# A fused four-layer network: head-pair products moved around a norm, expert weights loaded in halves, and one expert in plain float32

**Trace summary.** The page is one execution under the profiler, slowest core; times in us unless marked ns, Lnnn a source line. Parts: engine busy times, 40 slices in busy tenths (PEclk is TensorE's granted clock), DMA queues, the critical chain, the costliest instruction groups (busy, mean ns, idle before and its releaser), DMA issues.

```text
span 451.2 us, 6216 instructions; the slowest of 8 cores (439.4 to 451.2 us)
## 1 busy us (share of the span) xinstructions
PE 371.1 (82%) x1894; PEld 283.1 (63%) x1894; DVE 321.4 (71%) x1255; ACT 201.2 (45%) x467; POOL 172.8 (38%) x185
## 2 busy tenths in 40 slices
PE   6879969999999996897799994675544988788595
PEld 3669847777777763596276993554423767557455
DVE  6791474668768965963796854999999869746652
ACT  2445575556656731341444343215222578257022
POOL 4153121656756841441030400377666835000120
PEclk9999997888888887888699998558566999999888
DMA  8800134444445537000012100020000000000000
GB/s 205 294 2 2 32 93 130 114 117 120 119 101 132 107 125 232 1 1 0 1 48 84 57 1 1 0 58 1 1 0 1 3 1 2 0 1 0 2 0 12
DMA packets 11063, 24.85 MB, mean 55 GB/s; under 512 B 894, under 2 KB 5398, under 8 KB 10775
## 3 DMA queue, kind: packets, MB, share of 16 engines
q1 hardware_dynamic: 11011, 24.45, 19.7%
q10 hardware_dynamic: 20, 0.01, 0.0%
HBM read 23.35 MB, written 1.11 MB: 54 GB/s over the span
## 4 chain that ended last, share of the span: by engine, by line
PE 58%; DVE 27%; ACT 6%; POOL 3%; issue 3%; DMA 2%; SPq 0%; DVEq 0%; POOLq 0%
PE scores L832 9%; PE turned L851 8%; DVE selection L1650 8%; PE result L706 5%; DVE m8b L1643 4%; PE scores L879 4%; PE turned L846 3%; PE scores L659 3%; PE result L921 3%; PE turned L679 3%; PE scores L1022 2%; DVE probabilities L1666 2%; DVE mx L1664 2%; DVE xn L1581 2%; DVE sums L1675 1%
## 5 line engine op out<-in xcount | busy, mean ns | idle before, releaser
L2194 POOL TENSOR_TENSOR w_low<-expert_ring,w_high 128x512 fp32r<-128x512 f32 (+1 forms) x32 | 40.9, 1296 | 55.9 <-ACT w_high L1230 51.7
L1344 ACT ACTIVATE big<-scores,small_weights 128x512 f32<-128x512 f32 x64 | 41.9, 681 | 25.6 <-PE scores L832 24.0
L2119 POOL TENSOR_TENSOR rstd<-ve,minus_half 128x2 f32<-128x2 f32 (+1 forms) x16 | 10.9, 682 | 100.5 <-DVE ve L1574 100.5
L1650 DVE MATCH_REPLACE8 selection<-m8b,selection 128x77 f32<-128x77 f32 x192 | 40.2, 222 | 0.0
L706 PE MATMUL result<-values_X_X,big 128*128 128x128 f32 x260 | 38.9, 306 | 0.7 <-ACT big L1262 0.7
L706 PEld LDWEIGHTS result<-values_X_X,big 128*128 128x128 f32 x260 | 37.2, 221 | 2.4 <-ACT big L1262 1.5
L679 PE MATMUL turned<-ident,probabilities 128*128 128x128 f32 (+2 forms) x130 | 23.9, 310 | 17.6 <-POOL probabilities L2161 8.3
L659 PE MATMUL scores<-keys_X_X,queries 128*128 128x308 f32 x64 | 25.4, 531 | 15.6 <-ACT probabilities L1275 14.4
L2179 POOL TENSOR_TENSOR probabilities<-probabilities,rs 128x616 f32<-128x616 f32 (+1 forms) x20 | 22.2, 1113 | 40.1 <-DVE rs L1679 40.1
L832 PE MATMUL scores<-x_high,w_high 128*128 128x512 f32 x64 | 35.0, 546 | 2.9 <-POOL w_low L2194 2.9
L1262 ACT ACTIVATE big<-turned 128x384 f32<-128x384 f32 (+2 forms) x40 | 20.3, 512 | 35.1 <-PE turned L679 35.1
(11 more groups left out here) (272 smaller groups left out, 956.7 us busy)
## 6 DMA issues: line engine op xcount, KB each, us to landing
expert_ring<-in_experts SPq DMA_DIRECT2D x24, 512.0 KB, 5.0
productsF<-gates_by_row SPq DMA_DIRECT2D x16, 256.0 KB, 5.0
head_weights<-in_heads SPq DMA_DIRECT2D x1, 2048.0 KB, 14.0
head_weights<-in_heads3F SPq DMA_DIRECT2D x1, 2048.0 KB, 11.0
small_weights<-in_small SPq DMA_DIRECT2D x1, 832.0 KB, 8.0
values_by_rows<-values_X_X SPq DMA_DIRECT2D x1, 616.0 KB
values_X_X<-values_by_rows SPq DMA_DIRECT2D x1, 576.0 KB
values_by_rows<-values_X_X SPq DMA_DIRECT2D x1, 308.0 KB
```

Source lines behind the costliest of these rows:

```text
L1344: nc.scalar.activation(big[:, s, (slot_ + f) * SEQ:(slot_ + f + 1) * SEQ], sc[:, s, f % 2, :], ACT.Gelu, bias=bias1(e, f)).then_inc(*a.tic ...
L1650: nc.vector.match_replace(work, m8[:, s, h, :], src, TAKEN).then_inc(*v.tick())
L2194: nc.gpsimd.tensor_tensor(low[:, n % 2, cols], raw(n, part)[:, cols], exact(high[:, n % 2, cols]), ALU.subtract)\
```

**Old kernel.**

| | before |
|---|---|
| time, median of 3 runs | 453.18 us (450.76 to 468.74) |
| the profiled execution: its time | 452.98 us |
| its span, slowest of 8 cores | 451.2 us (439.4 to 451.2) |
| TensorE busy | 371.1 us (82%) |
| VectorE busy | 321.4 us (71%) |
| ScalarE busy | 201.2 us (45%) |
| GpSimd busy | 172.8 us (38%) |
| chain that ended last, by engine | PE 58%, DVE 27%, ACT 6%, POOL 3%, issue 3%, DMA 2% |
| mean granted TensorE clock, core 2 | 0.853 |

**Reference program.**

```python
def _L0_xattn_ref(query, key_in, value, Wq, bq, Wk, bk, Wv, bv, Wo, bo):      # 16 heads of 8
    ...
    attn = jax.nn.softmax(scores, axis=-1)
    ...
    return x @ Wo.T + bo

def _L0_ffn_ref(x, keys, w1, b1, w2, b2, rw, rb):                              # 16 experts, top 4
    E, TOP_K = (16, 4)
    F = 4 * D
    diff = x[:, :, None, :] - keys
    dist2 = jnp.sum(diff * diff, axis=-1)
    logits = -dist2 + jnp.einsum('bld,ed->ble', x, rw) + rb
    topv, topi = jax.lax.top_k(logits, TOP_K)
    w = jax.nn.softmax(topv, axis=-1)
    hidden = jax.nn.gelu(jnp.einsum('bld,efd->blef', x, w1) + b1, approximate=False)
    exp_out = jnp.einsum('blef,edf->bled', hidden, w2) + b2
    sel = jnp.take_along_axis(exp_out, topi[..., None], axis=2)
    fused = jnp.sum(w[..., None] * sel, axis=2)
    return fused

def _L1_xattn_ref(x, context, ln_gamma, ln_beta, w_q, w_kv, w_out, b_out, gate):   # 16 heads of 64
    xn = _layernorm(x, ln_gamma, ln_beta)
    q = (xn @ w_q).reshape(B, SQ, NUM_HEADS, DIM_HEAD)
    kv = context @ w_kv
    ...
    out = out @ w_out + b_out
    return out * jnp.tanh(gate[0])
...
x = x + _L0_xattn_ref(_layernorm(x, axis=-1), ctx_1024, ctx_1024, ...)
x = x + _L0_ffn_ref(_layernorm(x, axis=-1), ...)
x = x + _L1_xattn_ref(_layernorm(x, axis=-1), ctx_1024, ...)
x = x + _L1_ffn_ref(_layernorm(x, axis=-1), ...)          # 8 experts, each takes its 128 best tokens
x = x + _L2_xattn_ref(...); x = x + _L2_ffn_ref(...); x = x + _L3_xattn_ref(...); x = x + _L3_ffn_ref(...)
```

**Modification.** Three things. First, the head pairs of the second attention are issued later: parts 0 and 1 at the start of F0a (before and behind the turning of the normed tokens), part 2 within the first steps of F0; their intermediate lies in another buffer and part 2 uses other PSUM banks. ScalarE's four first weight roundings move into X0's last steps as a block. Second, an expert's weights come in two transfers, the first layer's half once the older expert's first-layer weights have been split (not once its result is done). Third, expert 15 is computed without the split: its hidden layer by four plain float32 products of 512 columns, its result by token in sixteen products of 128 columns on top of its bias, so that the gates are scalars of the token's partition. The sum of experts 0 to 14 is turned back between the third and the fourth tile of that result and added to the residual; expert 15 is then added by four gated additions.

```diff
...
@@ -75,6 +75,7 @@
             ("X0", "F0a", "F0", "N1", "X1", "G1", "R1", "X2", "N2", "X3", "F3")}
 NORM_STEPS = {"X0": 1, "F0a": 1, "N1": 1, "G1": 1, "X2": 1, "N2": 1, "X3": 1, "F3": 1}
 DENSE = 4
+LAST = E0 - 1
 F0_EACH, EXPERTS_EACH = E0 // THREADS, (E1 - DENSE) // THREADS
 PAIRS = H8 // 2
 PAIRS_EACH = PAIRS // THREADS
...
@@ -401,9 +402,9 @@
         def tokens(st, s):
             return [xs[:, 0, s, :]] if ST_TILES[st] == 1 else [xs[:, s, k, :] for k in range(T)]
 
-        def expert_in(n):
-
-            return w_in[n % RING], 16 * (n // RING + 1)
+        def expert_in(n, part):
+
+            return w_in[part][n % RING], 16 * (n // RING + 1)
 
         def gate_row(e):
 
@@ -451,6 +452,10 @@
 
             js = slice(0, 2) if UNIT_HEADS[st] == 8 else slice(u % 2, u % 2 + 1)
             return sc[:, s, js, 0:4 * KEYS].rearrange("p j (h k) -> p j h k", h=4)
+
+        def pair_banks(st, s, part):
+
+            return ((0, "t"), (1, "t")) if st == "X1" and part == 2 else ((s, "a"), (s, "b"))
 
         def turned_tile(s, tile):
 
@@ -501,6 +506,15 @@
                     sp.dma_start(gate_rows[:, e % ROWS_AHEAD, :], gate_rows_dram[e:e + 1, :].to_broadcast([P, SEQ]))\
                         .then_inc(row_in[e % ROWS_AHEAD], 16)
 
+                def expert_load(n, part):
+                    if n >= RING and part == 0 and n - RING < LAST:
+                        sp.wait_ge(*after("w1 parts", n - RING))
+                    elif n >= RING:
+
+                        sp.wait_ge(*after("expert out", n - RING))
+                    cols = slice(part * W_COLS, (part + 1) * W_COLS)
+                    sp.dma_start(ring[:, n % RING, cols], experts[n][:, cols]).then_inc(w_in[part][n % RING], 16)
+
                 for n in range(EXPERTS_ALL):
                     if n == RING:
                         repack("X1", 1)
@@ -511,12 +525,13 @@
                         sp.wait_ge(gates_out, 16 * THREADS)
                         for e in range(ROWS_AHEAD):
                             gate_row_load(e)
-                    if ROWS_AHEAD < n <= E0:
+                    if ROWS_AHEAD < n <= LAST:
                         gate_row_load(n - 1)
-                    if n >= RING:
-
-                        sp.wait_ge(*after("expert out", n - RING))
-                    sp.dma_start(ring[:, n % RING, :], experts[n]).then_inc(w_in[n % RING], 16)
+                    if n < RING:
+                        expert_load(n, 0)
+                    expert_load(n, 1)
+                    if RING <= n + 1 < EXPERTS_ALL:
+                        expert_load(n + 1, 0)
                     if n == E0 + RING - 1:
                         for g in range(THREADS):
                             sp.wait_ge(*after("values made", "X1", g))
@@ -571,25 +586,25 @@
 
                     wq, wk_, wv, wo = h1 if st == "X1" else h3
                     chunks = range(g * GROUP, (g + 1) * GROUP)
-                    for odd, b in enumerate("ab"):
+                    for odd, (p, b) in enumerate(pair_banks(st, s, part)):
                         r = slice(odd * DH, (odd + 1) * DH)
-                        claim(s, b, st, g, part)
+                        claim(p, b, st, g, part)
                         if part == 0:
                             pe.wait_ge(heads1_in if st == "X1" else heads3F_in, 16)
-                            if b == "a":
-                                keep_busy(s, b, f"pairs {st} {g}")
-                        elif b == "a":
+                            if odd == 0:
+                                keep_busy(p, b, f"pairs {st} {g}")
+                        elif odd == 0:
                             pe.wait_ge(*after("read", s, "b", st, g, 0))
                         for i, c in enumerate(chunks):
                             keys = slice(i * KEYS, (i + 1) * KEYS)
                             if part == 0:
-                                ins = nc.tensor.matmul(bank(s, b)[:, keys], (wk_, wv)[odd][:, c * P:(c + 1) * P],
+                                ins = nc.tensor.matmul(bank(p, b)[:, keys], (wk_, wv)[odd][:, c * P:(c + 1) * P],
                                                        small_("ctxT"), start=True, stop=True)
                             elif part == 1:
-                                ins = nc.tensor.matmul(bank(s, b)[:, keys], wq[r, c * P:(c + 1) * P],
+                                ins = nc.tensor.matmul(bank(p, b)[:, keys], wq[r, c * P:(c + 1) * P],
                                                        kvT[r, s, 0, keys], start=True, stop=True)
                             else:
-                                ins = nc.tensor.matmul(bank(s, b)[0:KEYS, i * D:(i + 1) * D], kvT[r, s, 1, keys],
+                                ins = nc.tensor.matmul(bank(p, b)[0:KEYS, i * D:(i + 1) * D], kvT[r, s, 1, keys],
                                                        wo[r, c * P:(c + 1) * P], start=True, stop=True)
                         ins.then_inc(*t.tick("pairs", st, g, part, odd))
                     if part == 2:
@@ -617,13 +632,13 @@
                     ins.then_inc(*t.tick("in t", s, st, "xn"))
 
                 def turned_back(st, s):
-                    claim(s, "t", st, "y")
-                    keep_busy(s, "t", "back " + st)
-                    pe.wait_ge(*(after("yT", st) if st == "F0" else after("yT", s, st)))
-                    for k in range(ST_TILES[st]):
-                        ins = nc.tensor.transpose(tb[:, s, k * P:(k + 1) * P], yT[:, s, k * P:(k + 1) * P],
+                    b = "ty"[s]
+                    claim(s, b, st, "y")
+                    pe.wait_ge(*after("yT", st))
+                    for k in range(T):
+                        ins = nc.tensor.transpose(bank(s, b)[:, k * P:(k + 1) * P], yT[:, s, k * P:(k + 1) * P],
                                                   ident[:, :])
-                    ins.then_inc(*t.tick("in t", s, st, "y"))
+                    ins.then_inc(*t.tick("turned back", s))
 
                 def norm(st, s):
                     yield from idle(NORM_STEPS[st])
@@ -735,13 +750,9 @@
                             values(k - 3)
                         if k >= 2 and len(chunks_of(st, k - 2)) == 2:
                             turn_probs(k - 2, 1)
-                        if st == "X0" and k >= units:
-                            head_pairs("X1", s, s, k - units)
                         yield
                     values(units - 1)
                     yield
-                    if st == "X0":
-                        head_pairs("X1", s, s, 2)
                     yield
 
                 def key_norms():
@@ -765,9 +776,12 @@
                 def router(st, s):
 
                     if st == "F0a":
+                        head_pairs("X1", s, s, 0)
                         if s == 0:
                             key_norms()
                         yield
+                        if s == 0:
+                            head_pairs("X1", s, s, 1)
                         turned(st, s)
                         yield
                     else:
@@ -792,6 +806,8 @@
                     ins.then_inc(*t.tick("logits", s, st))
                     yield
                     if st == "F0a":
+                        if s == 1:
+                            head_pairs("X1", s, s, 1)
                         yield from idle(steps_of(st) - 3)
                         return
                     if s == 1:
@@ -851,29 +867,59 @@
                                 ins = nc.tensor.matmul(tb[:, s, :], w, m, start=(f == n == 0), stop=False)
                         ins.then_inc(*t.tick("expert out", e))
 
+                    def last_hidden(part):
+                        if part == 0:
+                            pe.wait_ge(*expert_in(LAST, 0))
+                        for f in (2 * part, 2 * part + 1):
+                            claim(s, "ab"[f % 2], st, LAST, f)
+                            nc.tensor.matmul(sc[:, s, f % 2, :], raw(LAST, 0)[:, f * P:(f + 1) * P],
+                                             xnT[:, :, :].rearrange("p s q -> p (s q)"), start=True, stop=True)\
+                                .then_inc(*t.tick("hidden in", LAST, f))
+
+                    def last_result():
+                        claim(s, "t", st, LAST)
+                        pe.wait_ge(*expert_in(LAST, 1))
+                        nc.tensor.matmul(tb[:, s, :], first_row[:, :],
+                                         bias_row("b2_0 last").unsqueeze(1).to_broadcast([P, TILES, D]),
+                                         start=True, stop=False)
+                        for k in range(TILES):
+                            if k == TILES - 1:
+                                for p in range(THREADS):
+                                    turned_back(st, p)
+                            for f in range(FT):
+                                if k == 0:
+                                    pe.wait_ge(*after("hidden", LAST, f))
```

(116 more changed lines are left out.)

**Predicted.** TensorE was taken as the bound inside the expert stage, with idle time to win only before it and ScalarE nearly full there. Terms -3.0 - 0.2 + 1.9 = -1.3 us gave about 451.5 us, range 445.5 to 456 us.

**Effect.** New time over old: 1.0041, so close to no change.

| | before | after |
|---|---|---|
| time, median of 20 runs | 452.35 us (450.2 to 468.74) | 454.22 us (452.19 to 473.14) |
| ratio after to before | | 1.0041, interval 1.0023 to 1.0059 |
| the profiled execution: its time | 452.98 us | 454.29 us |
| its span, slowest of 8 cores | 451.2 us | 452.4 us |
| its span, median of 8 cores | 444.2 us | 447.1 us |

What follows compares the result with a forecast made beforehand.

Steps and rivals of the forecast that it cites:

- head pairs -3.0: Start of the expert stage: moved products fill TensorE's 3.74 us idle between 53 and 67 us; about 3.0 us won.
- weights in halves -0.2: Inside the expert stage: TensorE busy 63.05 of 63.20 us, so earlier weights give next to nothing, 0.2 us.
- expert 15 +1.9 us: End of the expert stage: 3.8 us more TensorE work, 1.9 us back from the chain behind; net 1.9 us lost.
- a lower clock: Part of the slower case: plain float32 lowers the granted clock; no separate size; slower by over 2%: 0.05.
- the ways to the other side: Delayed GELUs, late expert weights, expert 15's loss and a lower clock: about 463 us; slower by over 2%: 0.05.
- these late loads: Second and third expert starve some 6 us for loads behind the repacking of values; slower by over 2%: 0.05.
- grow by 3.8 us: Expert 15 on TensorE: from 6.6 us of products to 10.4 us, including the turning back of the sum.
- give 1.9 us back: Last product to norm: 3.06 us chain goes, four gated additions of about 1.2 us remain; 1.9 us come back.

**Why the time rose by 1.9 us instead of falling by 1.3.**

The main cause is TensorE's granted clock in the expert stage. In the measurement all eight cores fell to 0.81 of full speed at 73 to 75 us and stayed there for 57 to 91 us of the run in all, by the trace's clock records; TensorE had been busy since the stage began but for 1.0 us. The same program, measured later on two chips, had no stretch at 0.81 in its traces, though TensorE was as busy up to that point, and was 0.9% to 1.2% faster than the kernel before. Of 52 us of the stage in which TensorE was busy throughout, core 4 made 183 matmul instructions in the first measurement, at 0.81, and 208 in a later one, at 1.00. The forecast added up three terms (head pairs -3.0, weights in halves -0.2, expert 15 +1.9 us) and none for the clock of the stage: a lower clock stood only among the ways to the other side, put down to the plain float32 products. That omitted term turned the sign; the three terms were mis-sized too, as told below. Medians of the eight cores, in us (a is the first measurement, whose chip is not on record; b, c and d are three chips measured later):

| kernel | stage begins | its length | its clock | TensorE idle in it | norm reached | span |
|---|---|---|---|---|---|---|
| before, a (the page's execution) | 56.6 | 106.7 | 0.968 | 9.0 | 170.7 | 444.2 |
| changed, a | 53.3 | 111.4 | 0.885 | 3.1 | 171.6 | 447.1 |
| before, b | 56.4 | 106.1 | 0.968 | 8.5 | 170.6 | 442.7 |
| changed, c | 53.3 | 104.3 | 0.984 | 4.4 | 164.2 | 439.1 |
| changed, d | 53.3 | 104.7 | 0.992 | 5.0 | 164.4 | 439.5 |
| before with the weights in halves alone, d | 56.5 | 96.9 | 0.991 | 3.9 | 161.5 | 434.9 |

The lower clock goes with 111.4 - 104.5 = 6.9 us more of the stage, though TensorE waits less in it, and the norm is reached 7.3 us later. That turns a gain of 4 to 5 us in time (448.81 to 445.00 and 449.68 to 444.39 us) into a loss of 1.9.

Why the clock fell stays open. In the first measurement six of eight cores of the kernel before had no stretch at 0.81 (the other two had 145 us each), and they were the ones with 8.5 to 10 us of waits in the stage. It fits that filling these waits on all cores brought the clock down, but no kernel between the two ran there, and of the kernel before only one execution's clocks are on record; so this is argued and not shown. The plain float32 of expert 15 is not the reason: its first product stands at 152.7 us on core 5, and the clock fell at 73 us. The Trainium skill (TensorE: Matmul & The Clock Gate, "Seeing it yourself") tells of a peak-current limit that takes a whole die to 13/16 of the clock once three of its cores run dense matmuls. The level agrees (0.8125 in the records); the condition does not: on two chips eight cores ran 52.00 of 52.00 us busy at a clock of 1.00, and in the first measurement two cores of a die fell without the other two.

Point by point:

**The forecast took weights in halves for next to nothing (0.2 us), since TensorE was busy 63.05 us of 63.20 in the stage: of the three terms this one was furthest off.** That reading came from core 2, one of two cores at 0.81, where the ring of weights kept pace with a slow TensorE. At full clock it did not. Busy time of the stage on core 5 in the same execution, which was on record when the forecast was made (columns: stretch, length, busy us and number of instructions of PE, PEld, DVE, ACT, POOL, clock, DMA share, GB/s):

```profile
56.70:160.70 104.00, 94.00 (x374) 68.58 (x372) 76.80 (x92) 68.73 (x116) 63.39 (x44) 1.00 0.45 125
```

TensorE waits 10 us there. The same of core 4 of the kernel before, on a later chip:

```profile
57.40:160.40 103.00, 95.42 (x374) 69.50 (x372) 80.05 (x92) 68.83 (x116) 65.79 (x44) 0.98 0.41 126
```

The same of the kernel before with the halves alone:

```profile
56.60:152.80 96.20, 92.37 (x374) 69.09 (x372) 77.13 (x93) 67.34 (x116) 65.85 (x44) 1.00 0.45 135
```

And of the changed kernel, also at full clock:

```profile
53.80:157.70 103.90, 98.39 (x430) 73.53 (x429) 69.15 (x81) 67.87 (x118) 57.56 (x41) 1.00 0.43 124
```

On this core the halves alone take 103.00 - 96.20 = 6.8 us off the stage: TensorE idles 3.83 us instead of 7.58, and the same 374 instructions take 92.37 us instead of 95.42. Part of the latter is the clock: in the kernel before it fell to half (1.2 GHz) at 111.3 us, behind a wait of 1.84 us, and core 3 of the same execution, which had no such stretch, took 93.72 us. As a whole the kernel before with the halves alone took 437.41 us, ratio 0.9757 (0.9724 to 0.979), 11.4 us less than the kernel before on that chip. Undoing the halves in the changed kernel (in both with eight fillers fewer, products that only keep TensorE busy) cost 6.4 us, 451.09 against 444.67 us.

**The head pairs behind the attention were to win about 3.0 us: right at first, then lost again.** The stage begins 3.3 us sooner, and the idle time at its start fell from 3.3 us (0.8 and 2.5) to 1.0 us. But the third part, 2 x 1.53 us in the chain before, now stands inside the stage, and the values that it makes are repacked through DRAM by the queue that also brings gates and weights. Timeline of the transfer issues on core 4 with the halves alone (start us, us, engine line, operation, out<-in, count):

```profile
53.75 0.37 SPq L490 DMA_DIRECT2D values_by_rows<-values_X_X  x1
...
65.61 1.76 SPq L501 DMA_DIRECT2D productsF<-gates_by_row  x4
71.58 0.81 SPq L511 DMA_DIRECT2D expert_ring<-in_experts  x2
```

The same timeline of the changed kernel:

```profile
64.06 0.37 SPq L495 DMA_DIRECT2D values_by_rows<-values_X_X  x1
...
74.08 1.76 SPq L506 DMA_DIRECT2D productsF<-gates_by_row  x4
75.88 0.90 SPq L516 DMA_DIRECT2D expert_ring<-in_experts  x2
```

Everything up to the first loads of weights is 4 to 10 us later and then crowds. The chain of the changed kernel on that core holds one load of weights for 8.13 us, where the median load between 56 and 90 us takes 3.9 us with the halves alone and 6.8 us here:

```profile
76.36 8.13 DMA expert_ring<-in_experts
```

ScalarE and TensorE wait for it. Waits of ScalarE on the same core between 70 and 90 us (total, times, longest):

```profile
ACT w_high L1277 <- DMA expert_ring<-in_experts: 5.8, 1, 5.8
```

Waits of TensorE on it in the stage:

```profile
PE scores L848 <- POOL w_low L2249: 4.3, 2, 3.3
```

The gap, which starts between 77 and 87 us, is 1.2 to 4.1 us long on the eight cores and absent with the halves alone. The forecast named these late loads among the ways to the other side, at some 6 us; they came in this smaller size. The head pairs were not moved alone in any run. With halves and moved pairs but expert 15 split (and eight filler products fewer) the ratio was 0.9838, with the halves alone, on another chip, 0.9757: across chips, the move then lost about 0.8% or 3.6 us in time where 3.0 us were to be won.

**Expert 15 was to grow by 3.8 us and give 1.9 us back: right in sign, the return too large.** With expert 15 split again (both kernels with eight filler products fewer) the time was 441.30 against 444.67 us, so by the times the plain expert costs about 3.4 us; the one trace of each does not show where, as the plain one reaches the norm 0.7 us sooner there. At full clock the same count of columns gives 3.8 x 0.81 = 3.1 us more work, and the end of the stage gives back 1.3 us (7.7 to 6.4 us from the last product to the norm). Plain float32 did not lower the clock on that chip: the stage ran at 0.983 with the split expert and at 1.000 with the plain one.

Together, at full clock: the changed kernel has 430 - 374 = 56 instructions more on TensorE in the stage, 98.39 - 92.37 = 6.0 us (32 of them the third part of the pairs, an estimated 3.1 us, and 24 expert 15, about 3), and 5.51 - 3.83 = 1.7 us more idle. So the two other parts of the change put 7.7 us into a stage that the halves alone had brought to 96.2 us, for a start 2.8 us sooner on that core. On one chip the changed kernel took 445.00 us and the halves alone 437.41 us; by the medians 2.9 us of these 7.6 stand at the norm (164.4 against 161.5 us), the late store below adds about 1.4, and the rest is not located.

**Not foreseen: the last store.** TensorE's program became longer, and an instruction packet of 16 KB now falls behind its last product. It takes 1.0 to 1.5 us, eight packets of the output start only behind it, and the span ends 3.2 to 3.8 us after the last addition on seven of eight cores instead of 2.0 us. Waits of the transfer queue for the store on core 5, of the changed kernel with eight filler products fewer (it was 2.7 us with all of them):

```profile
SPq L544 <- DMA out_x<-x_res: 1.2, 1, 1.2
```

This is part of the measured 1.9 us, 1.4 us by the trace; two timings on one chip (444.39 us, and 445.05 us without the packet) were too coarse to show it. The Trainium skill (Runtime: NRT & Kernel Launch, "Instruction fetch mechanics") says that crossing a 16 KiB boundary of code is mostly hidden. The size agrees (16384 bytes); here the fetch was not hidden, as it fell on the last store.

**What to carry to other kernels.**

Read the stage on several cores before saying what bounds it: a core at 0.81 can hide waits that the others have, and here the page's core (4.2 us of waits in the stage, the six without a stretch at 0.81 had 8.5 to 10) priced the best part of the change at 0.2 us where it was worth 11.4 us alone and 6.4 us beside the others. When a change joins several ideas, weigh each alone: one gave 2.4%, and the others together gave 1.6% back. Ask of work that is moved later which transfers queue behind its result.

**What the runs showed that was not expected.**

- A wait can cost more than its length: with whole transfers the same 374 instructions on TensorE took 3.05 us longer on one core (95.42 against 92.37 us), at a clock of 0.98 against 1.00.
- The level of 0.81 came to pairs of cores, not to a die as a whole: in the first measurement of the changed kernel the second such stretch began at 97.6 us on cores 4 and 5 and at 100.1 us on 6 and 7, and in that of the kernel before cores 2 and 3 alone had any.
- With six filler products fewer at the norm ahead of the third layer's feed-forward, the stretch from there to the fourth attention's first product was 2.5 us longer in the profiled execution (35.2 against 32.7 us, clock 0.88 against 0.95), more than the 1.4 us that the shorter program gave at the end.
